# Storing each part of q and k once and reading the repeated rows of the score stacks several times

## The chip, the cores and the metric

The kernel runs on one core of one Trainium2 chip, as one program. The metric is the device time of one execution in microseconds (us), smaller is better. TensorE is PE here, VectorE DVE, ScalarE ACT, GpSimd POOL and SyncE SP. SP issues nearly all the DMAs; POOL issues the indirect ones.

## The reference

Sixteen sequences of 512 tokens and 256 channels pass through four residual layers, each behind a layer norm:

```python
x = x + _L0_attn_ref(_layernorm(x), ...)   # 16 heads of 16, rotary, causal, window of 128
x = x + _L0_ffn_ref(_layernorm(x), ...)    # router, top 2 of 8 experts, gated
x = x + _L1_attn_ref(_layernorm(x), ...)   # 16 heads, xpos, causal over all 512
x = x + _L1_ffn_ref(_layernorm(x), ...)    # product with a ternary weight
```

In both attentions q and k are turned by tables of cosine and sine, the scores are `q @ k` for each head, and the softmax over the allowed keys weighs v.

## The kernel before

**Three stages.** `pipeline` (L106) runs twice. As stage one, `a0` (`routed`), it computes the windowed attention, its output product and the router, and writes each token's row to the places of its two experts with indirect stores. `experts` (L1189) is stage two: 39 tiles of 512 rows. As stage three, `a1` (`mixed`), `pipeline` gathers the two expert rows of each token (`gather`, `mix`), then computes the causal attention and the ternary product.

**Exact scores from bf16 parts.** A product in bf16 has to give an f32 score. q and k are each split into three bf16 parts (`part`: ACT rounds, POOL subtracts), in the tile `parts` of 128 partitions. A head has 16 rows in each part; a stack of 6 x 16 = 96 rows holds, for q, parts 0 1 2, 0 1, 0 and, for k, parts 0 0 0, 1 1, 2. One matmul over 96 partitions (L1088, `S`) thus adds six products of parts. The stacks are the tiles `qst` and `kst`, two slots each.

**How the parts get there.** `store` (SP, L433) writes `parts` to DRAM and `stack` (SP, L443) reads it back with the heads turned, in four groups of four heads. Before, the DRAM copy holds all six rows of parts, repeated ones too: q is stored by 3 DMAs (3, 2 and 1 parts) and k by 6 (of one part, 256 KB each); a group of a stack is then one DMA of 96 rows of 4 KB for q and one for k.

**The order.** Every engine runs its own part of one list, `order`. It is merged from turns: turn `i` holds the main steps of sequence `i` (`T` scores and exponentials, `PV`), the maxima `S` of sequence `s = i + 1`, the preparation of `m = i + 2` (norm, turn, project, rope, part, store, stack), the ending of `o = i - 1`, and, in stage one, the eight indirect stores `scatter` of sequence `i - 2`. Each step has a position between 0 and 1 in its turn. A position only orders the steps on an engine; what holds a step is its semaphore waits. SP does not pace itself: it issues a DMA as soon as its waits and the DMAs ahead of it allow.

**Waits that matter here.** `scatter` (L502 to L507) on POOL waits for the router's row numbers and for the last group of the stacks of sequence `r + 3` (`stack_loaded`, L504). `S` on PE waits for its group of both stacks (L1081). `stack` group 0 waits for all stores of its sequence (L440); the last group, at position 1.0, also waits for the last `T` of the turn. In stage one, `fetch` (SP, L407) loads a piece of expert weights, `high` (ACT, L552) rounds it, `rest` (POOL, L475) subtracts, `keep` (SP, L412) stores both: 24 pieces, two a turn, in turns 0 to 11.

Of the kernel before, what the change touches and what calls it, by code (L numbers as in the profile page):

```python
# [13 lines left out]
BF16 = mybir.dt.bfloat16  # L14
# [5 lines left out]
B, T, D = 16, 512, 256  # L20
P = 128
# [11 lines left out]
STORED = (((0, 3), (0, 2), (0, 1)), ((0, 1), (0, 1), (0, 1), (1, 1), (1, 1), (2, 1)))  # L33
STORED_AT = ((0, 3, 5), (0, 1, 2, 3, 4, 5))
# [71 lines left out]
def pipeline(nc, name, x_in, x_out, w_all, w_out, tables, biases, window, scale, consts, routed, mixed, ternary_w):  # L106
# [18 lines left out]
    parts_d = nc.dram_tensor(f"{name}_parts_dram", [2, 2, NR, 2, P, T], BF16, kind="Internal").ap()  # L125
# [21 lines left out]
    def turn(i):  # L147
        s, m, o = i + 1, i + 2, i - 1
        out = []
        if 0 <= i < B:  # L150
            out += [(0.05, ("minus", i, 1, 0)), (0.205, ("minus", i, 1, 1))]
# [7 lines left out]
        if 0 <= o < B:  # L159
            out += [(0.02, ("flip", o, NG - 1)), (0.04, ("scale", o, NG - 1)), (0.065, ("back", o, 0)),  # L160
                    (0.08, ("back", o, 1)), (0.10, ("out", o, 0)), (0.12, ("out", o, 1)), (0.13, ("add", o, 0)),
                    (0.145, ("add", o, 1))]
            if routed:
                out += [(0.16 + 0.02 * t, ("stats2", o, t)) for t in range(NT)] + [(0.235, ("aggr2", o))]
            else:
                out += [(0.155 + 0.015 * t, ("stats2", o, t)) for t in range(NT)] + [(0.21, ("aggr2", o))]
            if routed:
                out += [(0.28 + 0.02 * t, ("norm2", o, t)) for t in range(NT)]
                out += [(0.15, ("y", o)), (0.50, ("turn2", o, 0)), (0.52, ("turn2", o, 1)), (0.58, ("score", o)),
                        (0.66, ("exp2", o)), (0.79, ("place", o))]  # L170
                out += [(0.615 + 0.0175 * k, ("gates", o, k)) for k in range(20)]
            else:
                out += [(0.235 + 0.015 * t, ("norm2", o, t)) for t in range(NT)]
                out += [(0.31, ("turn2", o, 0)), (0.325, ("turn2", o, 1)), (0.37, ("last", o, 0)), (0.385, ("last", o, 1)),
                        (0.40, ("final", o, 0)), (0.415, ("final", o, 1)), (0.42, ("y", o))]
        if routed and 0 <= i - 2 < B:
            out += [(0.115 + 0.014 * k, ("scatter", i - 2, k)) for k in range(2 * NT)]
        if routed:
            for j, at in ((2 * i, 0.06), (2 * i + 1, 0.40)):
                if 0 <= j < NE * NW // WCOLS:  # L180
                    out += [(at, ("fetch", j)), (at + 0.2, ("high", j)), (at + 0.21 + j % 2 * 0.02, ("rest", j)),
                            (at + 0.24 + j % 2 * 0.05, ("keep", j))]
            if i == B:
                out.append((0.03, ("pads",)))
        if 0 <= s < B:
            lo, hi = 0.03, 0.97
            out += [(lo + (hi - lo) * (k + 0.5) / NS, ("S", s, k // NSG, k % NSG)) for k in range(NS)]
            out += [(0.01, ("v", s)), (0.035, ("vcopy", s, 0)), (0.055, ("vcopy", s, 1)), (0.54, ("minus", s, 0, 0)), (0.68, ("minus", s, 0, 1))]
        for n, at in ((m, -0.5),) * (m == 0) + ((m + 1, 0.55 if routed else 0.435),) * (0 <= m + 1 < B):
            out.append((at, ("load", n)))  # L190
            if mixed:
                for t in range(NT):
                    out += [(at - 0.165 + 0.025 * t, ("gather", n, 0, t)), (at + 0.125 + 0.02 * t, ("mix", n, 0, t)),
                            (at + 0.135 + 0.025 * t, ("gather", n, 1, t)), (at + 0.285 + 0.02 * t, ("mix", n, 1, t)),
                            (at + 0.365 + 0.02 * t, ("stats", n, t))]
                out.append((at + 0.465, ("aggr", n)))
# [1355 lines left out]
```

## Time and profile before

| | us |
|---|---|
| median of 3 runs | 2998.28 |
| fastest, slowest | 2995.12, 3039.69 |
| profiled execution, device time | 2999.93 |
| its span, first to last instruction | 2998.3 |
| PE busy | 2523.5 (84%) |
| DVE busy | 1826.2 (61%) |
| ACT busy | 1379.4 (46%) |
| POOL busy | 926.2 (31%) |

The span is cut in 40 slices for the busy shares, in tenths:

```profile
PE   3788888888888399999999925888888888888897
DVE  3777867777785344444444436677676666766651
PEclk7899999999999699999999966999999999999998
```

A digit is the busy share of 75 us. Stage one fills slices 2 to 13, stage two 14 to 23, stage three the rest. PEclk is the clock that TensorE was granted. HBM was read for 301.48 MB and written for 188.35 MB.

### The profile page before, as it was taken

The numbers are of one execution on the slowest core, as the hardware profiler recorded it, in microseconds if no ns is written. First come the engines' busy times: TensorE is split into PE (matmuls) and PEld (weight loads), VectorE is DVE, ScalarE is ACT, GpSimd is POOL, SyncE is SP. The second block draws the span as 40 slices with busy tenths as digits, with TensorE's granted clock in tenths as the row PEclk, the third lists the DMA queues.
The fourth block names the chain that finished last, engine by engine and source line by source line (L and its number), as shares of the span: only waits on it lengthen the run. The fifth ranks groups of instructions, "written<-read, shape, count | busy, mean of one in ns | idle before, by whom it ended". The sixth has DMA issues, their size and how long they took to land. (4 is left out here: it accounts for less than half of the span.)

```text
span 2998.3 us, 51310 instructions
## 1 busy us (share of the span) xinstructions
PE 2523.5 (84%) x17745; PEld 1712.3 (57%) x17918; DVE 1826.2 (61%) x5704; ACT 1379.4 (46%) x2419; POOL 926.2 (31%) x863
## 2 busy tenths in 40 slices
PE   3788888888888399999999925888888888888897
PEld 2455555555555288888888823444444544444454
DVE  3777867777785344444444436677676666766651
ACT  1455555555555133333333311555555555555554
POOL 2445445544542200000000044333333333343300
PEclk7899999999999699999999966999999999999998
DMA  4665775676452577777777535434343444444320
GB/s 128 198 196 178 221 203 185 189 226 195 152 162 79 201 248 250 244 255 252 241 254 255 197 120 164 117 113 113 114 117 113 117 116 120 119 127 121 99 72 15
DMA packets 261846, 493.73 MB, mean 165 GB/s; under 512 B 25608, under 2 KB 192904, under 8 KB 251656
## 3 DMA queue, kind: packets, MB, share of 16 engines
q1 hardware_dynamic: 243736, 437.07, 47.0%
q0 software_dynamic: 17904, 54.02, 5.3%
q8 instruction: 117, 1.92, 0.3%
q14 instruction: 89, 0.73, 0.1%
HBM read 301.48 MB, written 188.35 MB: 163 GB/s over the span
## 5 line engine op out<-in xcount | busy, mean ns | idle before, releaser
L625 ACT ACTIVATE a_pr<-a_bank 128x512 f32<-128x512 f32 (+1 forms) x1152 | 642.3, 573 | 667.5 <-PE a_bank L991 516.6
L879 DVE CUSTOM_DVE_ANT_0 a_junk<-a_bank,a_smask 128x256 bf16<-128x256 f32 (+3 forms) x1536 | 656.7, 461 | 385.5 <-PE a_bank L1088 383.5
L1088 PE MATMUL a_bank<-a_kst,a_qst 96*128 96x256 bf16 (+3 forms) x2048 | 455.2, 295 | 179.0 <-DVE a_nmax L879 123.6
L1114 PE MATMUL a_bank<-a_qst,a_kst 98*128 98x256 bf16 (+3 forms) x2048 | 438.2, 290 | 18.7 <-ACT a_pr L625 16.7
L1088 PEld LDWEIGHTS a_bank<-a_kst,a_qst 96*128 96x128 bf16 x2048 | 164.6, 100 | 433.5 <-DVE a_nmax L879 236.8
L1132 PE MATMUL a_bank<-a_pr,a_va 128*32 128x256 f32 (+3 forms) x4096 | 355.5, 423 | 44.0 <-ACT a_pr L625 37.1
L1389 PE MATMUL e_bank<-e_xh,e_w 128*128 128x512 f32 x1248 | 390.7, 394 | 1.4 <-DVE e_xl L1370 1.4
L991 PE MATMUL a_bank<-a_mask,a_identb 128*128 128x128 bf16 (+2 forms) x979 | 288.0, 294 | 0.0
L1114 PEld LDWEIGHTS a_bank<-a_qst,a_kst 98*128 98x128 bf16 x2048 | 183.0, 101 | 137.6 <-ACT a_pr L625 64.2
L1389 PEld LDWEIGHTS e_bank<-e_xh,e_w 128*128 128x128 f32 x1248 | 229.4, 189 | 48.8 <-DVE e_xl L1370 1.8
L1389 PE MATMUL e_bank<-e_xl,e_w 128*128 128x512 f32 x624 | 246.3, 395 | 0.0
L1333 ACT ACTIVATE e_sa<-e_bank,e_b 128x512 f32<-128x512 f32 x156 | 107.5, 689 | 288.6 <-PE e_bank L1389 287.8
L1311 POOL DMA_DIRECT2D ys<-e_yt x39 | 29.5, 757 | 677.0 <-DVE e_yt L1351 659.5
L1362 DVE SCALAR_TENSOR_TENSOR e_gf<-e_bank,e_b,e_sa 128x512 f32<-128x512 f32 x156 | 117.2, 751 | 194.2 <-ACT e_sa L1333 194.2
L1403 PE MATMUL e_bank<-e_w,e_gh 128*128 128x256 f32 x1248 | 220.9, 278 | 2.9 <-DVE e_gl L1366 2.9
L505 POOL DMA_INDIRECT xs<-e_rn,e_row x128 | 125.9, 983 | 262.2 <-DMA a_kst<-a_parts_dram 162.6
L1403 PEld LDWEIGHTS e_bank<-e_w,e_gh 128*128 128x128 f32 x1248 | 192.3, 189 | 4.8 <-DVE e_gl L1366 3.4
L1132 PEld LDWEIGHTS a_bank<-a_pr,a_va 128*32 128x32 f32 x4096 | 84.1, 110 | 178.2 <-ACT a_pr L625 92.5
L1366 DVE TENSOR_TENSOR e_gl<-e_gf,e_gh 128x512 fp32r<-128x512 f32 x156 | 108.0, 692 | 109.8 <-ACT e_gh L1338 109.8
L1403 PE MATMUL e_bank<-e_w,e_gl 128*128 128x256 f32 x624 | 173.2, 278 | 0.0
L874 DVE TENSOR_REDUCE a_nmax<-a_bank 128x2 f32<-128x512 f32 (+1 forms) x192 | 130.0, 684 | 70.9 <-PE a_bank L991 70.9
L533 POOL TENSOR_TENSOR a_parts<-a_qk,a_parts 128x1024 bf16<-128x1024 f32 x64 | 139.3, 2177 | 91.9 <-ACT a_parts L600 91.6
(171 smaller groups left out, 4644.4 us busy)
## 6 DMA issues: line engine op xcount, KB each, us to landing
e_w<-ws_dram SPq DMA_DIRECT2D x39, 2048.0 KB, 9.2
a_parts_dram<-a_parts SPq DMA_DIRECT2D x224, 256.0 KB, 3.8
a_qst<-a_parts_dram SPq DMA_DIRECT2D x128, 384.0 KB, 6.9
a_kst<-a_parts_dram SPq DMA_DIRECT2D x128, 384.0 KB, 8.2
e_w<-ws_dram SPq DMA_DIRECT2D x39, 1024.0 KB, 6.0
a_parts_dram<-a_parts SPq DMA_DIRECT2D x32, 768.0 KB, 3.7
ws_dram<-a_ws SPq DMA_DIRECT2D x24, 1024.0 KB, 5.0
e_xg<-xs SPq DMA_DIRECT2D x39, 512.0 KB, 6.9
```

Of the source, the lines that this page charges most:

```text
L505: pool.indirect_dma_start(xs, bass.IndirectOffsetOnAxis(ap=row[r % 2][:, k, t:t + 1], axis=0), rn[r % 2][:, t, :], None).then_inc(scattere ...
L533: nc.gpsimd.tensor_tensor(parts[:, a, 2], qk[:, a], parts[:, a, 1], ALU.subtract)\
L625: nc.scalar.activation(pr[b][:, h:h + per, :], TB_[at % 2][:, 0:per * w].rearrange("p (h w) -> p h w", h=per), ACT.Exp, scale=scale).then_ ...
L874: last = nc.vector.tensor_reduce(nmax[:, qb, g * HG + h:g * HG + h + per], SB_[at % 2][:, 0:per * w].rearrange("p (h w) -> p h w", h=per), ...
L879: last = nc.vector.tensor_tensor_reduce(junk[:, at % 2, j * w:(j + 1) * w], SB_[at % 2][:, j * w:(j + 1) * w], smask[:, T - w:T], scale=-1 ...
L991: return nc.tensor.matmul(out, identb[:, :], rhs, start=False, stop=True, skip_group_check=True)
L1088: last = nc.tensor.matmul(out[:, j * w:(j + 1) * w], q[0:ROWS, hh, qb * P:(qb + 1) * P], k[0:ROWS, hh, k0:k0 + w], start=not whole or j == ...
L1114: nc.tensor.matmul(out[:, j * w:(j + 1) * w], k[0:AUG, hh, b * P:(b + 1) * P], q[0:AUG, hh, q0:q0 + w], start=(j == 0), stop=False, skip_g ...
L1132: last = nc.tensor.matmul(PVB[32 * j:32 * (j + 1), q0:q0 + w], va[i % 2][:, b, (g * HG + j) * VW:(g * HG + j) * VW + 32], pr[b][:, j, :], ...
L1362: nc.vector.scalar_tensor_tensor(gf[f % 2][:, :], BB[f % 2][:, :], b1[s.slot][:, FC + f:FC + f + 1], sa[f % 2][:, :], ALU.add, ALU.mult).t ...
L1389: last = nc.tensor.matmul(out[:, :], first(s.slot, low)[:, kc, col:col + P], x[s.slot][:, kc, :], start=(p == 0), stop=(p == 3 * KC - 1))
L1403: last = nc.tensor.matmul(YB[n][:, (t % 2) * D:(t % 2 + 1) * D], x[s.slot][:, f, t * P:(t + 1) * P], second(s.slot, low)[:, f, :], start=( ...
```

## The change

The six-row layout in DRAM goes; three rows of parts are left, stored by one DMA each for q and k. A group of the stacks is now read by six DMAs. For q they read parts 0 to 2, 0 to 1 and 0 (48, 32 and 16 rows); for k each reads one part, 3, 2 and 1 times (48, 32 and 16 rows), with a leading dimension of step 0 on the DRAM side. The counts of `parts_stored` and `stack_loaded` follow.

```diff
-STORED = (((0, 3), (0, 2), (0, 1)), ((0, 1), (0, 1), (0, 1), (1, 1), (1, 1), (2, 1)))
-STORED_AT = ((0, 3, 5), (0, 1, 2, 3, 4, 5))
+Q_ROWS = ((0, 0, 3), (3, 0, 2), (5, 0, 1))
+K_ROWS = ((0, 0, 3), (3, 1, 2), (5, 2, 1))
...
-                    for r, (p0, np_) in enumerate(STORED[a]):
-                        src = parts[:, a, p0:p0 + np_]
-                        dst = parts_d[m % 2, a, STORED_AT[a][r]:STORED_AT[a][r] + np_]
-                        sp.dma_start(dst.rearrange("r b p n -> p (r b) n"), src.rearrange("p r b n -> p (r b) n"))\
-                            .then_inc(parts_stored[a], 16)
+                    sp.dma_start(parts_d[m % 2, a].rearrange("r b p n -> p (r b) n"),
+                                 parts[:, a].rearrange("p r b n -> p (r b) n")).then_inc(parts_stored[a], 16)
...
-                    for a, dst in enumerate((qst, kst)):
-                        rows = parts_d[m % 2, a].rearrange("r b p n -> (r b p) n").rearrange("(d h) n -> d h n", h=H)
-                        sp.dma_start(dst[m % 2][0:ROWS, g * HG:(g + 1) * HG, :], rows[:, g * HG:(g + 1) * HG, :])\
+                    heads = slice(g * HG, (g + 1) * HG)
+                    rows = [parts_d[m % 2, a].rearrange("r b p n -> (r b p) n").rearrange("(d h) n -> d h n", h=H)
+                            for a in range(2)]
+                    for (r, p0, n), (rk, p1, nk) in zip(Q_ROWS, K_ROWS):
+                        sp.dma_start(qst[m % 2][r * DH:(r + n) * DH, heads, :], rows[0][p0 * DH:(p0 + n) * DH, heads, :])\
+                            .then_inc(stack_loaded[m % 2][g], 16)
+                        sp.dma_start(kst[m % 2][rk * DH:(rk + nk) * DH, heads, :],
+                                     rows[1][p1 * DH:(p1 + 1) * DH, heads, :].unsqueeze(0).broadcast_to([nk, DH, HG, T]))\
                             .then_inc(stack_loaded[m % 2][g], 16)
```

Second, positions move. In stage one the eight `scatter` steps go from 0.115 to 0.213 (0.014 apart) to 0.20 to 0.585 (0.055 apart), each with a further wait that holds it until ACT has done the exponentials ahead of it in the order. The ending of `o` comes 0.02 later, the router (`turn2`, `score`, `gates`) 0.04 to 0.085 later, and of the weight pieces the second `rest` of a turn goes from 0.63 to 0.46, ahead of the parts; `high` comes 0.08 after `fetch` instead of 0.20.

```diff
-            out += [(0.115 + 0.014 * k, ("scatter", i - 2, k)) for k in range(2 * NT)]
+            out += [(0.20 + 0.055 * k, ("scatter", i - 2, k)) for k in range(2 * NT)]
...
-            for j, at in ((2 * i, 0.06), (2 * i + 1, 0.40)):
+            for j, at in ((2 * i, 0.16), (2 * i + 1, 0.37)):
                 if 0 <= j < NE * NW // WCOLS:
-                    out += [(at, ("fetch", j)), (at + 0.2, ("high", j)), (at + 0.21 + j % 2 * 0.02, ("rest", j)),
-                            (at + 0.24 + j % 2 * 0.05, ("keep", j))]
+                    out += [(at, ("fetch", j)), (at + 0.08, ("high", j)), (at + 0.09, ("rest", j)), (at + 0.14, ("keep", j))]
...
-                out += [(0.615 + 0.0175 * k, ("gates", o, k)) for k in range(20)]
+                out += [(0.70 + 0.0142 * k, ("gates", o, k)) for k in range(20)]
...
+                    pool.wait_ge(exp_done, exps_before[st])
```

In stage three the gathers and the additions of expert rows (`gather`, `mix`, DVE L717) go from 0.27 to 0.78 to 0.66 to 1.075, the last ones thus into the start of the next turn; `shift` (POOL L540) goes from 0.50 to 0.76, `norm` from 0.03 to 0.165, `turn` from 0.18 to 0.21, and q's and k's `project` from 0.24 and 0.43 to 0.265 and 0.445.

```diff
+                steps = [(0.455, ("load", n)), (1.15, ("aggr", n))]
                 for t in range(NT):
...
+                    steps += [(0.66 + 0.025 * t, ("gather", n, 0, t)), (0.83 + 0.03 * t, ("mix", n, 0, t)),
+                              (0.85 + 0.03 * t, ("gather", n, 1, t)), (1.0 + 0.025 * t, ("mix", n, 1, t)),
+                              (1.085 + 0.015 * t, ("stats", n, t))]
...
-            out.append((0.50, ("shift", m)))
+            out.append((0.76, ("shift", m)))
...
-                p = 0.24 + 0.19 * a if mixed else 0.27 + 0.13 * a
+                p = 0.265 + 0.18 * a if mixed else 0.27 + 0.13 * a
```

## Rows read from the trace of the kernel before

**Rows 1.** Busy us (x instructions) PE, PEld, DVE, ACT, POOL, clock, DMA share, GB/s.

```profile
400.00:500.00 100.00, 88.93 (x727) 56.25 (x739) 78.17 (x348) 53.51 (x95) 52.21 (x45) 0.93 0.66 201
```

**Rows 2.** Same view: one turn of stage one, one of stage three.

```profile
438.00:496.40 58.40, 51.68 (x424) 33.18 (x427) 44.06 (x199) 32.46 (x57) 29.74 (x26) 0.94 0.66 200
...
2292.00:2364.00 72.00, 61.50 (x442) 35.38 (x445) 49.17 (x126) 38.77 (x72) 27.13 (x25) 0.95 0.40 118
```

**Rows 3.** PE's waits, 140 to 960 us (total us, times, longest).

```profile
PE a_bank L1088 <- DVE a_nmax L879: 30.5, 38, 1.6
```

**Rows 4.** PE's waits, 1900 to 2900 us.

```profile
PE a_bank L1088 <- DVE a_nmax L879: 65.0, 41, 2.5
```

**Rows 5.** DVE groups, 140 to 960 us: busy us, mean ns; idle before.

```profile
L757 DVE TENSOR_TENSOR a_ge<-a_bs 128x256 f32<-128x256 f32 x14 | 22.0, 1573 | 0.0
...
L755 DVE TENSOR_TENSOR a_gt<-a_bs 128x256 f32<-128x256 f32 x14 | 5.8, 418 | 0.0
```

**Rows 6.** DVE's additions of expert rows: group of 1900 to 2900 us.

```profile
L717 DVE SCALAR_TENSOR_TENSOR a_xt<-a_yg,a_gate,a_xt 128x256 f32<-128x256 f32 x104 | 98.0, 942 | 0.0
```

**Rows 7.** The same line over the run: ns min/median/max.

```profile
L717 DVE SCALAR_TENSOR_TENSOR a_xt<-a_yg,a_gate,a_xt x128: 468/481/2665, 1751.5 to 2784.9; 128x256 f32<-128x256 f32 x128
```

**Rows 8.** POOL in order of time, a turn of stage one (start, us).

```profile
449.19 1.09 POOL L505 DMA_INDIRECT xs<-e_rn,e_row  x1 [11.78 <-DMA a_kst<-a_parts_dram]
...
458.19 0.96 POOL L505 DMA_INDIRECT xs<-e_rn,e_row  x1 [0.30 <-issue]
...
461.11 2.37 POOL L475 TENSOR_TENSOR a_ws<-a_ws 128x1024 fp32r<-128x1024 f32 x1
...
465.16 1.29 POOL L522 TENSOR_TENSOR a_qk<-a_rt 128x512 f32<-128x512 f32 x1 [1.69 <-DVE a_rt L863]
...
480.46 2.33 POOL L533 TENSOR_TENSOR a_parts<-a_qk,a_parts 128x1024 bf16<-128x1024 f32 x1 [1.16 <-ACT a_parts L600]
```

**Rows 9.** SP's issues in order of time, around the same turn.

```profile
432.60 0.34 SPq L443 DMA_DIRECT2D a_qst<-a_parts_dram  x1
...
437.79 0.51 SPq L407 DMA_DIRECT2D a_ws<-in_we  x1
...
482.81 4.24 SPq L433 DMA_DIRECT2D a_parts_dram<-a_parts  x6
...
490.82 0.34 SPq L443 DMA_DIRECT2D a_qst<-a_parts_dram  x1
```

**Rows 10.** PE in the same turn: the first `S` product of new stacks.

```profile
442.27 0.39 PE L1088 MATMUL a_bank<-a_kst,a_qst 96*128 96x128 bf16 x4
```

**Rows 11.** ACT in the same turn.

```profile
457.02 1.04 ACT L552 CAST a_ws<-a_ws 128x1024 fp32r<-128x1024 f32 x1
```

**Rows 12.** POOL's waits, 200 to 1000 us.

```profile
POOL xs L505 <- DMA a_kst<-a_parts_dram: 162.6, 13, 22.4
```

**Rows 13.** The stack loads of L443, 384 KB each, issue to landing.

```profile
DMA to landing us min/median/max: 4.0/8.0/12.5
```

**Rows 14.** DMA packets, 2311 to 2314.5 us: one load `a_qst<-a_nmt` of 16 KB.

```profile
DMA packets 19, 0.02 MB, mean 7 GB/s; under 512 B 2, under 2 KB 18, under 8 KB 18
```

**Rows 15.** DMA packets, 2331.5 to 2336 us: one load of 512 KB, 128 partitions.

```profile
DMA packets 529, 0.53 MB, mean 118 GB/s; under 512 B 16, under 2 KB 528, under 8 KB 528
```

**Rows 16.** GB/s in 40 slices of 1745 to 1760 us, loads before stage three.

```profile
GB/s 423 508 360 442 283 198 257 410 366 213 257 328 355 393 415 344 382 399 399 393 366 388 350 383 378 372 342 379 316 259 216 222 217 218 243 288 258 191 235 202
```

**Rows 17.** DMA packets, 2363.5 to 2372 us, stack loads alone.

```profile
DMA packets 583, 2.05 MB, mean 241 GB/s; under 512 B 85, under 2 KB 85, under 8 KB 582
```

**Rows 18.** PE in a turn of stage three, in order of time.

```profile
2340.32 0.34 PE L1088 MATMUL a_bank<-a_kst,a_qst 96*128 96x384 bf16 x1 [0.70 <-DVE a_nmax L874]
...
2343.35 0.50 PE L1088 MATMUL a_bank<-a_kst,a_qst 96*128 96x384 bf16 x1 [2.48 <-DVE a_nmax L879]
```

**Rows 19.** SP's first stack load of two turns of stage three.

```profile
2358.14 0.32 SPq L443 DMA_DIRECT2D a_qst<-a_parts_dram  x1
...
2429.76 0.32 SPq L443 DMA_DIRECT2D a_qst<-a_parts_dram  x1
```

More of the change, by code:

```diff
@@ L123, in pipeline @@
     NTAB = tables.shape[0]
-    parts_d = nc.dram_tensor(f"{name}_parts_dram", [2, 2, NR, 2, P, T], BF16, kind="Internal").ap()
+    parts_d = nc.dram_tensor(f"{name}_parts_dram", [2, 2, 3, 2, P, T], BF16, kind="Internal").ap()
     def main_steps(i):
@@ L150, in turn @@
         if 0 <= i < B:
-            out += [(0.05, ("minus", i, 1, 0)), (0.205, ("minus", i, 1, 1))]
+            out += [(0.05, ("minus", i, 1, 0)), (0.19, ("minus", i, 1, 1))]
             main = main_steps(i)
@@ L159, in turn @@
         if 0 <= o < B:
[L160 to L166, printed above, removed]
+            out += [(0.02, ("flip", o, NG - 1)), (0.04, ("scale", o, NG - 1)), (0.085, ("back", o, 0)),
+                    (0.10, ("back", o, 1)), (0.12, ("out", o, 0)), (0.14, ("out", o, 1)), (0.15, ("add", o, 0)),
+                    (0.165, ("add", o, 1))]
@@ L187, in turn @@
             out += [(lo + (hi - lo) * (k + 0.5) / NS, ("S", s, k // NSG, k % NSG)) for k in range(NS)]
-            out += [(0.01, ("v", s)), (0.035, ("vcopy", s, 0)), (0.055, ("vcopy", s, 1)), (0.54, ("minus", s, 0, 0)), (0.68, ("minus", s, 0, 1))]
-        for n, at in ((m, -0.5),) * (m == 0) + ((m + 1, 0.55 if routed else 0.435),) * (0 <= m + 1 < B):
-            out.append((at, ("load", n)))
+            out += [(0.01, ("v", s)), (0.035, ("vcopy", s, 0)), (0.055, ("vcopy", s, 1)), (0.575 if mixed else 0.505, ("minus", s, 0, 0)), (0.68, ("minus", s, 0, 1))]
+        for n, back in ((m, 1), (m + 1, 0)):
+            if not 0 <= n < B or n == m and m and not mixed:
+                continue
             if mixed:
+                steps = [(0.455, ("load", n)), (1.15, ("aggr", n))]
                 for t in range(NT):
[L193 to L196, printed above, removed]
-            else:
-                out += [(at + 0.25 + 0.02 * t, ("stats", n, t)) for t in range(NT)] + [(at + 0.33, ("aggr", n))]
+                    steps += [(0.66 + 0.025 * t, ("gather", n, 0, t)), (0.83 + 0.03 * t, ("mix", n, 0, t)),
+                              (0.85 + 0.03 * t, ("gather", n, 1, t)), (1.0 + 0.025 * t, ("mix", n, 1, t)),
+                              (1.085 + 0.015 * t, ("stats", n, t))]
+            else:
+                steps = [(0.55, ("load", n)), (0.88, ("aggr", n))] + [(0.80 + 0.02 * t, ("stats", n, t)) for t in range(NT)]
+            out += [(at - back, st) for at, st in steps if n == 0 and back or n and int(at) == back]
         if biases and 0 <= m < B:
-            out.append((0.50, ("shift", m)))
+            out.append((0.76, ("shift", m)))
         if biases and m == 0:
@@ L205, in turn @@
         if 0 <= m < B:
-            out += [(0.03 + 0.02 * t, ("norm", m, t)) for t in range(NT)]
-            out += [(0.18 if mixed else 0.20, ("turn", m, 0)), (0.195 if mixed else 0.215, ("turn", m, 1))]
+            out += [(0.165 + 0.01 * t if mixed else 0.03 + 0.02 * t, ("norm", m, t)) for t in range(NT)]
+            out += [(0.21 if mixed else 0.20, ("turn", m, 0)), (0.225 if mixed else 0.215, ("turn", m, 1))]
             for a in range(2):
-                p = 0.24 + 0.19 * a if mixed else 0.27 + 0.13 * a
+                p = 0.265 + 0.18 * a if mixed else 0.27 + 0.13 * a
                 out += [(p, ("project", m, a)), (p + 0.04, ("rope", m, a, 0)), (p + 0.065, ("rope", m, a, 1)),
                         (p + 0.15, ("part", m, a, 0)), (p + 0.21, ("part", m, a, 1)), (p + 0.27, ("store", m, a))]
-            out += [(0.70 + 0.04 * g, ("stack", m, g)) for g in range(NG - 1)] + [(1.0, ("stack", m, NG - 1))]
+            out += [(0.72 + 0.04 * g, ("stack", m, g)) for g in range(NG - 1)] + [(1.0, ("stack", m, NG - 1))]
         return out
@@ L220, in pipeline @@
     flip_use = counted([st for st in order if st[0] != "minus" or st[3]], ("flip", "back", "minus"))
+    exps_before = {st: sum(other[0] == "T" for other in order[:n]) for n, st in enumerate(order) if st[0] == "scatter"}
     ctx = ExitStack()
@@ L1080, in _ @@
                     if n == 0:
-                        pe.wait_ge(stack_loaded[s % 2][g], 32 * (s // 2 + 1))
+                        pe.wait_ge(stack_loaded[s % 2][g], 96 * (s // 2 + 1))
                     pe.wait_ge(max_done, max(0, at - 1))
```

17 lines of the change are left out of this document (9 added, 8 removed).

## Prediction

> **What bounds the kernel now.** I read the busy times by stretches first, then the waits of PE, then a turn on each engine in order of time, then the DMA views. In stage one PE is busy for 89 of 100 us at a granted clock of 0.93, DVE for 78 [rows 1]; in a turn of 58.4 us PE has 51.7 us of work, DVE 44.1, POOL 29.7, and in stage three 61.5 of 72 [rows 2]. So PE sets the pace in both pipelines, with 7 and 10 us of holes a turn. Part of the holes waits for DVE's maxima: 30.5 us in 140 to 960 us, 65.0 us in 1900 to 2900 us [rows 3, 4]. Two things stretch DVE there. An operation L757 takes 1573 ns, while L755, of the same shape, takes 418 [rows 5]; the additions of expert rows take 942 ns on average, 481 as the median and up to 2665 [rows 6, 7]. In stage three a hole of 2.48 us ends at 2343.35, and the product after it takes 0.50 us where the same form took 0.34 before [rows 18]: after the hole PE runs at the lower clock level.
>
> Then the reader should see a second ring of work, which is close to PE's. Once a turn it goes: first stack load issued at 432.60 [rows 9]; the last group has landed when POOL's wait ends at 449.19; eight indirect stores to 459.15; ropes from 465.16; last part done at 482.79 [rows 8]; six stores, landed; first stack load of the next sequence at 490.82 [rows 9]. That is 58.2 us, the same as PE's turn, and its legs are 16.6, 16.0, 17.6 and 8.0 us. POOL waits in it for the stacks 13 times, 162.6 us in all [rows 12]. The first maxima product of the new stacks runs at 442.27 [rows 10], 9.7 us after their first load's issue, while a stack load takes 4.0 to 12.5 us to land [rows 13]. There is hardly any slack on this side.
>
> **The stores.** Of 12 parts (256 KB each) written per sequence 6 are left. SP's nine issues become two; the six for k hold it for 4.24 us [rows 9], a single one for some 0.7. The last leg of the ring, 8.0 us, becomes 0.7 plus a landing of 3.8 (8.0 less 4.2 today), 4.5 us: minus 3.5 us a turn in both pipelines. The bytes saved are 32 x 1.5 MB, 50 MB, but no wait above ends on them.
>
> **The stack loads.** The bytes read stay 3 MB a sequence; the DMAs go from 8 to 24. What matters is over how many of the 16 DMA engines each is spread. A load of 512 KB over 128 partitions leaves 512 packets of 1 KB and 16 small ones [rows 15]; the load of `a_nmt`, whose target counts 2 in its first dimension, leaves 16 packets of 1 KB and only 2 small ones [rows 14]. I read the small ones as one end mark per engine that took part: two there, sixteen here. The new k reads have 3 and 2 in the first dimension of their DRAM side, against 48 and 32 partitions. So I take them to run on 3 and 2 engines, the same first ones, each with 16 rows of 4 KB. The Trainium skill has this as a rule (DMA: Bandwidth & Descriptors, section Why a DMA increments its semaphore by 16 and not by 1): the engine count is the largest number up to 16 that divides both sides' slowest dimension, and its Rules for kernel authors warn of a leading broadcast of step 0. By that rule the counts are 3 and 2 as well; the trace agrees for the 2 of the small load.
>
> The two busiest engines then carry, for each group of heads, 3 + 2 + 1 rows for q and 16 + 16 + 1 for k: 39 rows or 160 KB, against 12 rows (48 KB) now. Time for that: in the best long stretch all engines move 383 to 399 GB/s [rows 16], 25 GB/s each, so 6.4 us; when all sixteen read the stacks at once they move 241 [rows 17], 15 each, so 10.6 us. Few engines compete now, so I take 6.4 us, and 10.6 as the other end. Four groups: 25.7 us, plus a fixed part of 3.0 (the 4.0 us of the fastest load [rows 13] less 1 us of its 24 KB at 25 GB/s): the last group lands 28.7 us after the first issue, where it took 16.6. If the loads were spread evenly this term would be zero. It hides nowhere in stage one, since `scatter`, on POOL, waits for exactly this group; behind it stand the second layer norm's scalars, the weight remainder, ropes and parts, and for the scalars ACT. The small load of row maxima and the weight piece fetched at 437.79 [rows 9] queue on the same engines. ACT rounds that piece at 457.02 [rows 11], 19 us after the issue; it would now land about 30 us after the first stack issue, so ACT waits some 5 us too. SP's issues grow from 0.9 to about 3 us a group, less than the 6.4 and so hidden.
>
> **The moved steps, stage one.** With one indirect store ahead of the norm instead of eight, 7 x 1.27 = 8.9 us leave the second leg (16.0 us); but products and ropes, which waited for nothing before, now come late behind ACT, so I take 10 us: minus 6.0. Five indirect stores (6.4 us) and the odd remainder (2.4 [rows 8]) enter the third leg, whose own holes (1.16 and the like) swallow some 3.9: plus 4.9. The ring becomes 28.7 + 10.0 + 22.5 + 4.5 = 65.7 us, against 58.2: plus 7.5 a turn. Scatter waits for stacks in 13 turns: plus 97.5 us. PE's own work of 51.7 us fits in 65.7, so what the move takes from DVE (L757 and its neighbour, 2 x 1.15 us a turn) is worth nothing there. In the three other turns it is worth about 3 us each (2.2 us of the wait in rows 3 and some clock), minus 9; the two first stacks, which PE awaits, cost 3 us each: plus 6.
>
> **The moved steps, stage three.** 2358.14 to 2429.76 is a turn, 71.6 us [rows 19]. No scatter hangs on the stacks; the first group (issue 5 to 9 us before the turn's end, landing 9.4 us later) is needed 4 us into the turn, so the slower loads are covered there, and if that cover were gone each turn would pay 6 us a group. The eight additions move to where POOL has no long operation: 8 x (942 - 481) = 3.7 us of DVE a turn. PE waits 65.0 us in 14 turns [rows 4], 4.6 us each, and after them runs some 6.7 us at the lower clock, worth 3.3. Upper bound 8 us; lower bound nothing, since the last additions, norm and transposes now form a chain at the start of the turn. I take 4 us: 16 x 4 = minus 64.
>
> **Sum.** On the profiled execution's own 2999.9 us (span 2998.3; 1.6 above the median): 2999.9 + 97.5 - 9 + 6 - 64 = 3030.4. Stage two is untouched.
>
> **Rivals.** *Spread evenly:* the repeated reads use all 16 engines. Then the ring shortens by 3.5 us or more, 16 x 3 us come in stage one and 64 in stage three: 2888, faster. For it speaks only that I infer the engine count from marks. *Few engines, but the ring has slack:* ropes and parts catch up in the holes, and stage one stays at 58.4: 2999.9 - 64, some 2936. Against it stands that the ring is as long as the turn now. *The busy engines at 15 GB/s (slower):* the last group lands after 45.4 us, the ring gets 16.7 us longer still, 13 times: 3248; it decides from about 7.3 us a group on, where the sum passes 3075 (slower by over 2% from 3060). Rows 17's 241 GB/s speak for it, but that is with sixteen readers. *Stage three gains nothing:* the additions only move the holes to the chain at the turn's start: 3094, slower.
>
> **How the numbers follow.** Forecast case 0.58, with its own range 2975 to 3090 (of it 0.42 within 2%, 0.15 slower, 0.01 faster); even spread 0.13, faster; ring with slack 0.13, half of it faster, half within 2%; 15 GB/s 0.06 and no gain in stage three 0.10, slower. That gives faster 0.20, same 0.49, slower 0.31. Two per cent, 60 us, is about what a measurement of this kernel can tell from no change. The range from 2925 to 3110 leaves out the even spread and the 15 GB/s, 0.19.
>
> **What would show it.** The small packets fall per k read to 3 and 2, and stack loads of k land after 9 us and more, 20 or more in a group queued behind others; HBM bytes written fall from 188 to 138 MB. POOL's wait before the first indirect store grows from 12.5 us to over 15, stage one's turn is 64 to 68 us with PE busy under 80%, ACT waits for `a_ws`. Stage three's turn is 66 to 69 us and its additions near 0.5 us. The prediction is wrong if k's loads land as fast as q's, if stage one's turn stays at 58, or if stage three's does not shrink.

## The result and the profile after

The changed kernel takes 3200.55 us (median of 10 runs, 3195.94 to 3207.57); the kernel before, beside it, 2997.46. The ratio is 1.068, 95% interval 1.0668 to 1.0690: 203 us slower. The forecast was 3030.4, the range 2925 to 3110: off by 170 us, with a chance of 0.49 on a change within 2% and of 0.31 on a slower kernel.

The page of the profile after, the lines on the whole span:

```profile
span 3206.4 us, 51614 instructions
PE 2579.5 (80%) x17745; PEld 1743.1 (54%) x17918; DVE 1769.6 (55%) x5704; ACT 1372.8 (43%) x2419; POOL 922.7 (29%) x863
...
DMA packets 213848, 443.42 MB, mean 138 GB/s; under 512 B 26760, under 2 KB 144904, under 8 KB 203656
...
HBM read 301.48 MB, written 138.02 MB: 137 GB/s over the span
```

Fifty MB less are written, as worked out, and nothing that shows came of it. The small packets answer the prediction's first sign. The same line of the page before:

```profile
DMA packets 261846, 493.73 MB, mean 165 GB/s; under 512 B 25608, under 2 KB 192904, under 8 KB 251656
```

If a DMA leaves one end mark for each engine that it runs on, the kernel before makes 16 x 17 = 272 a sequence (9 stores, 8 loads). The changed one makes 32 for its two stores and, for each of four groups, 48 for q and 3 + 2 + 16 for k: 308. That is 36 more, in 32 sequences 1152, and the two pages differ by 26760 - 25608 = 1152. With all loads on 16 engines the rise would have been 4608.

Where the 208 us between the two spans lie can be read from SP's first stack load of each sequence, which both kernels have. The 15 intervals of stage one sum to 846.2 us before and 993.3 after (+147); those of stage three to 1048.8 and 1096.0 (+47); what lies between the stages took 9 us more, the tail 9 more, the head 4 less.

Busy times by stretches, one turn of stage one and one of stage three (columns as in rows 1):

```profile
431.40:499.30 67.90, 52.02 (x418) 33.38 (x418) 42.15 (x198) 32.44 (x57) 29.61 (x26) 0.92 0.47 148
2541.40:2615.30 73.90, 62.80 (x444) 36.32 (x440) 48.01 (x127) 37.80 (x70) 27.18 (x26) 0.93 0.35 95
```

PE has the same 52 us of work as before [rows 2], now in a turn of 67.9 us: its holes grew from 7 to 16 us. So what the turn gained is waiting, not work. The ring of the prediction on its two queues, SP's issues first:

```profile
431.39 0.33 SPq L441 DMA_DIRECT2D a_qst<-a_parts_dram  x1
...
444.64 2.46 SPq L441 DMA_DIRECT2D a_qst<-a_parts_dram  x1
447.14 0.78 SPq L443 DMA_DIRECT2D a_kst<-a_parts_dram  x1
447.96 2.50 SPq L441 DMA_DIRECT2D a_qst<-a_parts_dram  x1
...
495.41 0.36 SPq L429 DMA_DIRECT2D a_parts_dram<-a_parts  x1
...
499.32 0.33 SPq L441 DMA_DIRECT2D a_qst<-a_parts_dram  x1
```

and POOL in the same turn:

```profile
465.60 1.10 POOL L507 DMA_INDIRECT xs<-e_rn,e_row  x1 [26.89 <-DMA a_kst<-a_parts_dram]
...
473.56 1.29 POOL L524 TENSOR_TENSOR a_qk<-a_rt 128x512 f32<-128x512 f32 x1
...
493.25 2.13 POOL L535 TENSOR_TENSOR a_parts<-a_qk,a_parts 128x1024 bf16<-128x1024 f32 x1
```

The legs are 34.2 us (431.39 to 465.60), 8.0, 21.8 and 3.9; predicted were 28.7, 10.0, 22.5 and 4.5. SP's stores shrank as said [rows 9 for before], and each store lands in 3.8 us.

Why the first leg is long is seen best in stage three, where little else is under way. DMA over 40 us from 2541.0, just before a first stack load, in slices of 1 us (tenths of the 16 engines, then GB/s):

```profile
DMA  7796789999995114445511161111111111100000
GB/s 221 176 242 135 156 230 152 139 197 201 205 201 135 61 74 139 123 107 184 135 74 78 70 180 49 53 53 61 49 53 49 53 53 49 52 22 0 16 0 0
```

For a dozen us nearly all engines are at work. Then the share falls to between a tenth and a half, and from the 24th to the 34th us it is a tenth at 49 to 53 GB/s, once 61: two engines of 16, at some 25 GB/s each, finish alone. Before, the same 3 MB moved at 241 GB/s [rows 17] and were over in some 15 us.

The waits that changed (total us, times, longest). Of the whole run:

```profile
POOL xs L507 <- DMA a_kst<-a_parts_dram: 355.7, 13, 37.6
...
ACT a_ws L554 <- DMA a_ws<-in_we: 123.2, 21, 13.1
```

PE's, in 140 to 1100 us (stage one):

```profile
PE a_bank L1142 <- ACT a_ou L636: 85.7, 28, 6.8
PE a_bank L1090 <- DVE a_nmax L881: 30.5, 38, 1.5
```

The first of them in the kernel before, 140 to 960 us:

```profile
PE a_bank L1140 <- ACT a_ou L634: 1.6, 4, 0.6
```

And 2000 to 3050 us after (stage three):

```profile
PE a_bank L1090 <- DVE a_nmax L881: 61.2, 53, 5.9
PE a_bank L1011 <- ACT a_xn L563: 48.3, 14, 3.7
```

POOL's wait of [rows 12] more than doubled. PE does not wait for POOL itself: in stage one it waits for ACT's `a_ou`, 85.7 us in all where the kernel before showed 1.6, and ACT stands in its queue in front of the weight piece `a_ws`, whose load lies behind the stack loads. In the turn shown SP issues that load at 450.97, right behind the last stack load; ACT waits 9.48 us for it until 466.06, half a us after POOL's wait ends, and PE's wait of 6.19 us for `a_ou` ends at 468.13. In stage three the wait of [rows 4] is nearly what it was (61.2 for 65.0) and a new one of 3.5 us a turn (3.7 at most) has come, for the last normalised tile at the turn's start.

### The profile page after: what moved, and what is told of

It is laid out like the page before. It is cut to its first block and busy times, and to the rows that moved or that the text cites. A ratio compares the mean times of both kernels' runs of the same rounds, so it can differ in the third digit from the quotient of the medians.

```text
span 3206.4 us, 51614 instructions
## 1 busy us (share of the span) xinstructions
PE 2579.5 (80%) x17745; PEld 1743.1 (54%) x17918; DVE 1769.6 (55%) x5704; ACT 1372.8 (43%) x2419; POOL 922.7 (29%) x863
## 2 busy tenths in 40 slices
DMA packets 213848, 443.42 MB, mean 138 GB/s; under 512 B 26760, under 2 KB 144904, under 8 KB 203656
## 5 line engine op out<-in xcount | busy, mean ns | idle before, releaser
L1090 PE MATMUL a_bank<-a_kst,a_qst 96*128 96x256 bf16 (+3 forms) x2048 | 475.0, 306 | 184.3 <-DVE a_nmax L881 107.7
L1116 PE MATMUL a_bank<-a_qst,a_kst 98*128 98x256 bf16 (+3 forms) x2048 | 450.6, 298 | 25.9 <-ACT a_pr L627 23.5
L1134 PE MATMUL a_bank<-a_pr,a_va 128*32 128x256 f32 (+3 forms) x4096 | 369.9, 439 | 41.3 <-ACT a_pr L627 37.8
L993 PE MATMUL a_bank<-a_mask,a_identb 128*128 128x128 bf16 (+2 forms) x979 | 294.8, 301 | 0.0
L1142 PE MATMUL a_bank<-a_ident,a_ou 128*128 128x128 f32 x512 | 85.2, 292 | 102.5 <-ACT a_ou L636 101.5
```

Of the source, the lines that this page charges most:

```text
L993: return nc.tensor.matmul(out, identb[:, :], rhs, start=False, stop=True, skip_group_check=True)
L1090: last = nc.tensor.matmul(out[:, j * w:(j + 1) * w], q[0:ROWS, hh, qb * P:(qb + 1) * P], k[0:ROWS, hh, k0:k0 + w], start=not whole or j == ...
L1116: nc.tensor.matmul(out[:, j * w:(j + 1) * w], k[0:AUG, hh, b * P:(b + 1) * P], q[0:AUG, hh, q0:q0 + w], start=(j == 0), stop=False, skip_g ...
L1134: last = nc.tensor.matmul(PVB[32 * j:32 * (j + 1), q0:q0 + w], va[i % 2][:, b, (g * HG + j) * VW:(g * HG + j) * VW + 32], pr[b][:, j, :], ...
```

## Experiments

The theory with the result in hand: (a) the few-engine reads of k make the stacks land late; (b) engines that execute in order, POOL in front of the scatters and ACT in front of the weight piece, hand the delay to PE; (c) the moved steps cost something by themselves. The rivals: the new order is the main loss; or more, smaller transfers are. "Landing" below is the time from the first stack load to the first indirect store that waited for the stacks, in the turns of stage one between 400 and 800 us; "stage one" and "stage three" are sums of the 15 intervals, of one profiled execution each. Each ratio is to the kernel before on the same chip.

**e1: the moved steps alone.** The order of the changed kernel and the scatters' new wait for an exp; stores and loads as before.

```
-  out += [(0.115 + 0.014 * k, ("scatter", i - 2, k)) ...]
+  out += [(0.20 + 0.055 * k, ("scatter", i - 2, k)) ...]   (and all other due times of the diff)
```

> Only the moved steps and the further wait of the indirect stores; stores and stack loads as in the kernel before (9 stores, 8 loads a sequence). Theory few-engines (the repeated k reads run on 3 and 2 DMA engines, and that is the loss): nothing of the loss is here, 2940 to 3010 us; stage one's turn 56 to 58 us. Theory order (the moved steps are the loss): about 3150 to 3200. Stage three alone: its turn was 71.6 us before and 73 to 75 in the changed kernel, with a new wait of PE for ACT's norm; if the new order causes that by itself it is here too (73 or more), if the slow loads cause it by delaying the gathers it is 70 or less.

3042.7 us, ratio 1.017 (1.0138 to 1.0201). Stage one 876.7 (+31), stage three 1059.3 (+11), of it the first interval 64.9 for 53.7. The expected 2940 to 3010 us and my -64 and -9 were not there: the moves cost 46 us. Stage three's turn, 71 to 73 us, fell between the two values expected for it. Three more kernels with the same stage three (e7, e8 and e16 below) give 1072.5, 1070.9 and 1068.7 for its sum, so e1's 1059.3 is the lowest of four and the moves cost 11 to 24 us there.

**e2: the stores and loads alone**, in the old order.

```
-  two loads a group (96 rows of q, 96 of k), twelve parts stored
+  six loads a group (Q_ROWS, K_ROWS), six parts stored
```

> Only the stores and stack loads of the change, all steps in the old order. Theory few-engines: the loss is here, 3130 to 3220 us, stage one's turn 65 us or more, the first indirect store more than 30 us after the first stack load's issue. Theory order: within 20 us of the kernel before.

3261.9, ratio 1.087 (1.0846 to 1.0894): 265 us over before, 61 over the changed kernel and 42 over the range expected. Stage one 1075.3, with a landing of 36 us; stage three 1072.2. Waits of PE, ACT and POOL, 140 to 1180 us:

```profile
PE a_bank L1134 <- ACT a_pr L627: 137.5, 13, 19.0
...
ACT e_rn L576 <- POOL a_shift L499: 155.9, 13, 19.1
...
POOL xs L507 <- DMA a_kst<-a_parts_dram: 357.2, 13, 36.5
```

Here the chain is plain: 13 times, once a turn, POOL waits for the stacks, ACT for POOL's `a_shift` behind the scatters, PE for ACT's exps. The new order as a whole spares 62 of the 265 us; it is not the main loss but what keeps it smaller. That it does so by taking the norm's scalars out from behind seven of the scatters is my reading of ACT's wait for `a_shift`, 155.9 us here and 36.3 in the changed kernel; that move was not undone by itself on the new loads. The theory that the order is the main loss falls.

**e3: the changed kernel, each copy of k read by a DMA of its own**, 16 rows over all engines; same bytes, 36 stack loads a sequence for 24.

```
-  sp.dma_start(kst[rk*DH:(rk+nk)*DH, heads], rows[1][p1*DH:(p1+1)*DH, heads].unsqueeze(0).broadcast_to([nk, DH, HG, T]))
+  for c in range(nk):
+      sp.dma_start(kst[(rk+c)*DH:(rk+c+1)*DH, heads], rows[1][p1*DH:(p1+1)*DH, heads])
```

> The changed kernel, but each repeated k read as 3, 2 and 1 DMAs of 16 rows, so no DMA has a leading count of 3 or 2: 36 loads a sequence instead of 24, the same bytes. Theory few-engines: the loss goes, 2930 to 3010 us, stage one's turn 56 to 60 us, POOL's wait for the stacks down from 27 us to some 15. Theory many-DMAs (more and smaller loads and SP's issues are the loss): slower than the changed kernel, 3230 us or more.

3066.1, ratio 1.0235 (1.0211 to 1.026): 134 of the 203 us are gone. Stage one 880.4, 4 us from e1's; stage three 1084.0, 25 over e1's. The expected 2930 to 3010 left out what the moves cost.

**e4: the changed kernel without the scatters' wait for the stacks.**

```
-  if r + 3 < B:
-      pool.wait_ge(stack_loaded[(r + 3) % 2][NG - 1], 96 * ((r + 3) // 2 + 1))
```

> The changed kernel without the indirect stores' wait for the last group of the stacks (the wait orders traffic, no data). Theory ring (stage one's turn is set by stack loads, POOL's wait, ropes, parts): the turn falls from 67.7 us, but ACT still waits for the weight piece behind the loads, so to 61 to 65 us: 3100 to 3160. If PE's wait for the stacks or ACT's for the weights sets the turn, it stays at 67 to 68 and the time within 15 us of 3200.

3175.9, ratio 1.0604 (1.0586 to 1.0621): 25 us better, where 40 to 100 were expected, and the turns stay at 67 to 69 us while weight pieces are fetched; the last two, without them, take 58.6. PE's and ACT's waits, 140 to 1080 us:

```profile
PE a_bank L1140 <- ACT a_ou L634: 74.2, 29, 7.2
...
ACT a_ws L552 <- DMA a_ws<-in_we: 98.9, 14, 10.7
```

The ring through POOL was taken away and a second path, as long, was left. The indirect stores could not start much earlier either: the new wait for an exp alone holds the first of them until 25.3 us after the first stack load. The ring predicted the turn to 2 us and still was not the only thing that set it.

**e11: e4, with the weight fetches at 0.45 and 0.66 of the turn for 0.16 and 0.37**, their split 0.12 behind instead of 0.08.

> The changed kernel without the scatters' wait for the stacks (as e4) and with its weight fetches at 0.45 and 0.66 of the turn for 0.16 and 0.37, their split 0.12 behind, so that no fetch stands in the queues behind the stack loads. e4's turns stayed at 67 to 69 us while there were fetches and were 58.6 without. If ScalarE's wait for the fetched piece (12 us a turn in e4) took the place of GpSimd's: turns of stage one 59 to 62 and 3,080 to 3,130 us. If the few engines' own load of work a turn is the bound, the turns stay at 66 to 69, 3,160 to 3,200.

3137.0, ratio 1.0462 (1.0444 to 1.0479). Turns of 64 to 65 us; stage one 935.7 for e4's 974.9. ACT's wait for `a_ws` is 55.3 us in 12 times, not nothing. So the second path is real; the expected 59 to 62 us were not reached, and what holds these turns at 64.5 I did not isolate. The two waits together are worth 58 of the 147 us of stage one; the few-engine reads leave the rest through other ways.

**e12: the two-copy read split into two DMAs, the three-copy read left.**

```
-  one DMA of 2 copies x 16 rows
+  two DMAs of 16 rows (the DMA of 3 copies stays)
```

> The changed kernel with the two copies of the middle k part read by two DMAs of 16 rows each for one of 32; the three copies of the first are still one DMA. If rows fall on as many engines as a DMA has copies, the busiest engine has some 16 + 7 = 23 rows a group for 39, and the stacks land 20 to 24 us after the first issue for 34: GpSimd's wait 15 to 20 us a turn for 27, turns of stage one 61 to 64, 3,090 to 3,140 us. If a DMA of three copies does not run on three engines, or the two-copy one is spread anyhow, there is little of it: 3,170 to 3,200.

3130.8, ratio 1.0436 (1.0419 to 1.0454), as expected; landing 28.4 us for 34.2, later than the expected 20 to 24; stage one 909.8. Its DMA view in stage three, 40 us from a first stack load:

```profile
DMA  7787799999999999997221121111100000000000
GB/s 225 197 188 184 148 242 160 119 176 156 193 143 225 184 184 201 168 180 115 61 74 74 61 82 74 78 66 78 74 33 12 0 0 0 16 0 0 0 0 0
```

The tail has changed from 49-53 to 61-82 GB/s, mostly 74 to 78, and is some 10 us long: three engines at 25, where the DMA of three copies alone remains. With two- and three-copy DMAs, two engines carried both. The end marks say the same. The page of e12, then that of e13 below:

```profile
DMA packets 217689, 443.45 MB, mean 141 GB/s; under 512 B 30600, under 2 KB 148744, under 8 KB 207496
```

```profile
DMA packets 217305, 443.44 MB, mean 145 GB/s; under 512 B 30217, under 2 KB 148361, under 8 KB 207113
```

The sum of above with 3 + 16 + 16 + 16 marks for k gives 30600 for e12. With 16 for each of e13's six loads a group it gives 30216, one less than its page shows. This is where the Trainium skill's rule (DMA: Bandwidth & Descriptors, section Why a DMA increments its semaphore by 16 and not by 1), by which the slowest dimension of both sides sets the number of engines, would put the counts; the traces agree for 2, 3 and 16.

**e13: the changed kernel, copies inside, rows outside.** The same 24 loads and bytes; the rows of both stacks are permuted alike.

```
-  dst q[r*DH:(r+n)*DH] <- rows[0][p0*DH:(p0+n)*DH]
+  dst q[r*DH:(r+n)*DH] <- rows[0][p0*DH:(p0+n)*DH].rearrange("(c d) h n -> d c h n", d=DH)
-  src k .unsqueeze(0).broadcast_to([nk, DH, HG, T])
+  src k .unsqueeze(1).broadcast_to([DH, nk, HG, T])
```

> The changed kernel with the same 24 loads, bytes and order, but each load of q and k written row by row with the copies inside (16 rows outside, 3, 2 or 1 copies inside), so that a DMA has 16 outer steps instead of 3 or 2; the rows of both stacks are permuted alike, so the scores are the same sums. If a DMA runs on as many engines as its outer dimension has steps, the tail at 50 GB/s is gone, the stacks land 19 to 23 us after the first issue, and the time is e1's plus little: 3,040 to 3,070 us. If reading the same rows several times is slow in itself, it stays over 3,120.

3067.5, ratio 1.0252 (1.0226 to 1.0278), the same as e3. DMA, 40 us from a first stack load of stage three:

```profile
DMA  6699999999999999999960000000000000000000
GB/s 225 168 270 250 201 213 176 168 139 246 209 148 229 180 156 246 217 184 160 209 131 12 4 0 0 0 0 8 0 0 0 6 10 0 0 0 0 0 0 16
```

The tail is gone and the traffic ends after 21 us. Nothing but the order of the dimensions of the DMAs was changed: 133 us. POOL no longer waits for the stacks in front of the scatters; its wait there, 140 to 1000 us, is now the new one for an exp:

```profile
POOL xs L508 <- ACT a_pr L628: 275.8, 23, 28.2
```

**e14: e13 in the order of before.**

> As e13, in the order of before. By the line through e6 (19 us from the first load to the scatters, turns 59.5), e5 (24.5 and 64.5) and e2 (36.5 and 75.5): a landing of 20 to 23 us gives turns of stage one of 60 to 63 and 3,015 to 3,055 us. If small DMAs are what slows e5, 24 of them land sooner than 36 and it is under e5's 3,071 by 20 us or more; if repeated reading is, it lands as late as e5 and gives 3,060 to 3,080.

3038.5, ratio 1.015 (1.0129 to 1.0171), as expected for a landing of 20 to 23 us. Landing 22.9 us, stage one 883.3, stage three 1051.4. To e2 it differs by the same two lines, and by 223 us.

**e5: e3 in the order of before.**

> Order of operations of before; each part stored once; the three q reads of after; the repeated k rows read with one DMA of 16 rows for each copy (3, 2 and 1 of them). If the transfers cost only where few engines carry them, and the moved steps cost what e1 showed by itself (+46 us), this is e3 without that cost: 2,990 to 3,035 us, turns of stage one 57 to 60 us, GpSimd's wait for the stacks about 13 us a turn. If the new order is needed by the stores and loads as now made (more issues on SyncE's queue, 36 stack loads a sequence for 12), it is 3,070 or above, with turns of stage one over 62 us. If fewer bytes are worth something by themselves it is under 2,985.

3071.3, ratio 1.0253 (1.0235 to 1.027), where the expectation had the theory that the new order is needed. Landing 25.3, stage one 917.3, stage three 1051.0. With 36 loads the old order is no better than the new (e3, 3066.1); with 24 (e14, e13) it is better by 29.

**e6: q alone stored once**, read by three DMAs a group; all of k as before.

```
-  q: 3 stores, one load of 96 rows      +  q: 1 store, loads of 48, 32 and 16 rows
```

> Order of operations and all of k as before; only q is stored once, in one store of 768 KB for three, and read as three DMAs a group (48, 32 and 16 rows) for one. q needs no repeated row within a read, so no read runs on few engines. If the saved 0.75 MB a sequence of writes is worth something by itself: 2,930 to 2,975 us with turns of stage one of 55 to 57. If the transfers lie hidden, or the k stores end last anyhow: within 20 us of before, turns 58.

3011.6, ratio 1.0045 (1.003 to 1.006). Landing 19.0, stage one 860.6. The kernel differs in two things, three parts of 256 KB less to write and eight more loads for each sequence, and together they cost 14 us. By e15's price of a load (below) the eight loads alone would be some 13, so the smaller store saves nothing that shows.

**e15: the kernel before, a group's load of k made as six DMAs of 16 rows.** Stores, rows and bytes as there.

```
-  one load of 96 rows      +  for c in range(6): a load of rows c*DH:(c+1)*DH
```

> Kernel before, all stores and bytes as there, with the load of a group's 96 rows of k made as six DMAs of 16 rows (28 stack loads a sequence for 8). If the number of DMAs slows the transfers (each shorter, with its own end), the stacks land 21 to 24 us after the first issue, turns 61 to 64, 3,030 to 3,065 us. If e5 was slow because the same rows are read several times, this stays within 20 us of before, landing at 17 to 19 us.

3028.0, ratio 1.0105 (1.008 to 1.013): between the two expectations. Landing 19.0 for 16.9. Twenty more DMAs a sequence cost 33 us; the number is one part of what e5 lost.

**e9: e5 with the first three groups of heads in one load**, 18 stack loads a sequence for 36.

> e5 (old order, each part stored once, the repeated k rows read by DMAs of 16 rows) with the loads of the first three groups of heads made as one: 18 stack loads a sequence for 36, same bytes, same even spread. In e5 SyncE issues its 36 loads from 515.34 to 534.56, 19.2 us, and GpSimd's wait for them ends 24.4 us after the first one (before: 16.6). If SyncE's issuing is what is late now, this shortens the loads by some 6 to 9 us a turn: turns of stage one 58 to 61 for 65, 3,000 to 3,030 us. If the transfers themselves are (reading twice the same rows, or small pieces), the turns stay at 63 to 65 and the time within 20 us of e5's 3,071.

3300.4, ratio 1.0993 (1.097 to 1.1016), a miss of 270 us, and a confounded experiment: the first `S` products of a sequence now wait for three groups.

```profile
PE a_bank L1090 <- DMA a_kst<-a_parts_dram: 305.2, 32, 32.7
```

That is 9.5 us for each of 16 sequences in both pipelines. It still tells one thing. SP issued these loads in 12 us for 19, and the first indirect store came 28 us after the first one, not earlier than e5's 25: SP's issuing was not what made e5 late.

**e7 and e10: where the moved steps cost.** e7 has them in stage three alone, all else as before; e10 is e7 with stage three's turn, project and stack steps 0.01 to 0.03 of a turn later.

```
e7   turn = turn_new if mixed else turn_old
e10  -  (0.21, turn) (0.225, turn), project at 0.265 + 0.18 a, stack from 0.72
     +  (0.24, turn) (0.255, turn), project at 0.29 + 0.165 a, stack from 0.73
```

> Kernel before with the moved steps in stage three alone (its norm, turn, minus, load, gather and mix steps), the other stages in the old order, all stores and loads as before. If stage three's new order costs what its first turns in e1 showed: about 11 us, 3,003 to 3,015 us, first S to S turn of stage three 65 us for 54, the others 71 to 72. My prediction's step for stage three says -64 us: 2,930 to 2,945. What is missing to e1's +46 us would be stage one's: it should leave about 35 us there.

> e7 (new order in stage three alone) with the turn, project and stack steps there 0.01 to 0.03 of a turn later (turn at 0.24 and 0.255, project at 0.29 and 0.455, stack from 0.73). In e7 TensorE waits 3.7 us in each turn of stage three for the last a_xn of ScalarE (48.3 us in 14 times), which it does not in the kernel before, while its waits for VectorE's maxima fell from 65.3 to 36.1 us. If that chain behind the late mixes is what eats my -64: turns of stage three 68 to 70, 2,960 to 2,990 us. If the turn of stage three is held by something else, the wait only moves to a later place: turns 71 to 73, within 12 us of e7's 3,020.

e7: 3019.8, ratio 1.0079 (1.0047 to 1.011), stage three 1072.5 (+24), of it 11 in the first two intervals. PE's and DVE's waits there, 1868 to 2878 us:

```profile
PE a_bank L1077 <- ACT a_xn L629: 48.3, 14, 3.7
PE a_bank L1156 <- DVE a_nmax L947: 36.1, 53, 3.2
...
DVE a_xt L785 <- DMA a_yg<-ys,a_yrow: 52.1, 32, 5.7
```

The kernel before had no wait for `a_xn` there and 65.0 us for the maxima [rows 4]. The relief that I counted on came: 29 us. It was paid for by 48.3 us in front of the first transposes, since mixes, statistics, norm and transposes now follow one another without a gap. e10: 3039.1, ratio 1.0132 (1.0115 to 1.015), stage three 1100.5. The same view of e10, 1868 to 2900 us:

```profile
PE a_bank L1200 <- ACT a_pr L693: 48.0, 46, 3.8
PE a_bank L1086 <- DVE a_rt L927: 44.0, 26, 2.6
```

The wait for `a_xn` is gone; that for `a_pr` went from 8.4 in e7 to 48.0 and that for `a_rt` from 23.7 to 44.0. The expectation (68 to 70 us a turn) fails; the turn grew to 75. The gap behind the norm makes the projections and stores later too, which I take for the reason; it was not tried by itself.

**e8 and e16: which move costs in stage one.** e8 is e1 with the scatters issued where they were, without the exp wait; e16 is e1 with the weight fetches, their split and store back where they were.

> e1 with the scatters of stage one issued where the kernel before issues them (from 0.115 of the turn, 0.014 apart) and without their new wait for an exp. If the wait and the late scatters lengthen stage one's turns (59 to 62 for 57 to 59): 3,005 to 3,015 us, turns 57 to 59. If it is another of the moves (the weight fetches, the norms behind them, the late loads): within 10 us of e1's 3,043, turns 60 to 62.

> e1 (all moved steps, old stores and loads) with stage one's weight fetches, their split and their store back at the places of before. If they cost the 28 us that e1 lost in stage one: turns there 57 to 59 for 60 to 62, 3,010 to 3,025 us. If it is the steps of the sequence before (back, out, norm2, score, gates, moved 0.02 to 0.08 later) or the shift, it stays within 12 us of e1's 3,043.

e8: 3046.7, ratio 1.0167 (1.014 to 1.0193), stage one 874.5: the scatters and their new wait cost nothing by themselves. e16: 3034.7, ratio 1.0142 (1.0123 to 1.0161), stage one 861.4: the fetches are 15 of the 31 us. The other 15 lie in steps that I did not undo one by one, among them the first three stack groups, which the change also puts 0.02 of a turn later. In the medians e16 is only 8 us under e1, within the noise of the two; the sum of stage one is steadier, 846, 845 and 843 in three kernels with the old order there (before, e7, e10).

## Why the prediction was wrong, point by point

| kernel | stack loads, order | landing, us | stage one | stage three | median |
|---|---|---|---|---|---|
| before | 8, old | 16.9 | 846 | 1049 | 2997 |
| e6 | 16, old | 19.0 | 861 | 1049 | 3012 |
| e15 | 28, old | 19.0 | 870 | 1050 | 3028 |
| e14 | 24 even, old | 22.9 | 883 | 1051 | 3038 |
| e5 | 36 even, old | 25.3 | 917 | 1051 | 3071 |
| e2 | 24 few, old | 36.4 | 1075 | 1072 | 3262 |
| e1 | 8, new | - | 877 | 1059 | 3043 |
| e13 | 24 even, new | - | 880 | 1091 | 3067 |
| e3 | 36 even, new | - | 880 | 1084 | 3066 |
| e12 | 28, three engines, new | 28.4 | 910 | 1120 | 3131 |
| after | 24 few, new | 34.2 | 993 | 1096 | 3201 |

A dash stands where the new wait for an exp, and not that for the stacks, releases the first scatter, so that its time tells nothing of the landing.

**The mechanism, right.** The repeated reads run on 3 and 2 engines (tails of 75 and 50 GB/s, e12 and after, and the end marks), the scatters wait for them, and the even spread takes two thirds of the loss away (e3, e13). The rival of an even spread, given 0.13, would have been a kernel at 3067 and not at 2888.

**The landing, mis-sized.** Predicted 28.7 us, measured 34.2 (33.2 to 35.3 over five turns). 640 KB on each of the two busiest engines in some 35 us are 18 GB/s: between my two ends of 25 and 15. The 25 holds in the tail; before it, all sixteen are at work and share less than 250 GB/s. I took one end for the whole time.

**The turn of stage one, nearly right.** 65.7 predicted, 67 to 68 measured after the first few. I counted 13 turns at +7.5 us. The 15 intervals sum to +147: twelve at 9.5 us on average, and three before the first scatter that waits for stacks, 33 us together (the second and third are 65 us for 48.5 and 53.6). There the cause is not POOL's wait. Between 40 and 230 us PE itself waits for the stacks three times, 35.2 us in all (before, in 40 to 200, twice and 22.0), and ACT for `a_ws` 21.6 us. In the old order those two intervals are 64.6 and 65.8 (e2), with e13's even loads 51.2 and 57.8, so it is again the few-engine reads; how the two waits share the 33 us was not followed further.

**"It hides nowhere in stage one".** True of the old order only: there each us of later landing costs about 0.8 us a turn from e6 to e2 (17 us and 215 us in some 15 turns). In the new one the wait for an exp holds the first scatter until some 25 us after the first stack load whatever the stacks do (e4 25.3), so e13's stacks, which are there by then, cost nothing in stage one (880 for 877). A landing at 28.4 (e12) costs 30 us more, one at 34.2 costs 113. I gave ACT's wait for `a_ws` "some 5 us too" and left it out of the sum; it was a path of its own.

**Stage three, the step that failed.** Of the 178 us between the forecast and the profiled execution (3208.1), 111 lie in stage three (-64 forecast, +47 measured), 53 in stage one (+94.5 forecast, +147 measured) and 14 in the stretches around them. I put -64 us there, 4 us a turn, with the chain at the turn's start as the reason for a lower end of nothing. The moves by themselves were below nothing: +11 (e1) to +24 (e7). The mechanism was half right: the wait for the maxima fell by 29 us in e7, and 48.3 us of PE's wait for `a_xn` came in its place, so the chain that I named as a bound was the result. The additions' mean fell too, as the group of 2000 to 3100 us after shows

```profile
L719 DVE SCALAR_TENSOR_TENSOR a_xt<-a_yg,a_gate,a_xt 128x256 f32<-128x256 f32 x112 | 80.6, 719 | 68.3 <-issue 44.3 <-DMA a_yg<-ys,a_yrow 24.0
```

against 942 ns and no idle time in [rows 6]. It gained 0.2 us an addition and lost 0.6 in waiting for each, so DVE was not earlier at the end of the additions.

**Loads covered in stage three.** In the old order they are, if evenly spread: e14 and e5 are 2 to 3 us over before there, e2's few engines 23. In the new order even loads (1084 and 1091) are 25 to 32 us over e1 and 11 to 22 over e7, which has the same stage three, and I had no term for that. e3 and e13 show it; why the later norm and the later loads disturb each other was not tried by itself.

**The sum in hand.** Moved steps +46 (e1), more and smaller loads read evenly +24 (e13 or e3 less e1), few engines +133 (after less e13): 203. The split holds in this sequence only: in the old order even loads cost 44 us (e14) and few engines 223 more (e2). My sum had +97.5 for the ring, moved steps and few engines together, and -67 for the rest.

## What to carry to other kernels

A DMA that repeats its source should have the rows outside and the copies inside: the changed kernel lost 133 us, two thirds of all it lost, to the order of two dimensions. Saved bytes count only if a wait ends on them; here 50 MB fewer written are worth nothing that shows, and further DMAs in a queue that something waits for cost (twenty a sequence 33 us, e15). When a late transfer is found, look for every engine that executes in order and has a wait on that queue: taking away POOL's alone left ACT's, as long, and a time 25 us better instead of the 40 to 100 expected.

## What the runs showed of the hardware that was not expected

- A few busy engines hold up the issuer as well. With the backlog in place, single stack loads of q held SP for 2.46 and 2.50 us, where 0.33 to 0.43 is usual; the longest of the run was 3.67 us, in the kernel before 0.73 (1.46 for a load of k). In e13, with the same 24 loads spread evenly, no stack load held it for more than 1.83 us.
- Reading a row several times, evenly spread, seems slower than reading stored copies. In stage three e5 and e14 move their 3 MB at some 140 to 220 GB/s in 19 to 20 us with the engines shown nine tenths busy. The kernel before needs 14 to 15 us at about 240, e15, whose loads of k are as small but each of rows of their own, 16 us. The number of loads explains the 2 us of e15; of the 3 to 4 more of e14, with fewer loads, the repeated rows are what is left. That is by elimination, and what makes them slow the trace doesn't show.
- Larger pieces did not help: e9, with half of e5's loads and three groups in every second one, landed no sooner (28 us for 25).
- Left open: e12 is longer in stage three than the changed kernel (1120 for 1096), though its busiest engines have less to do (25 rows a group for 39).
